# Two attentions with small heads recast from full-height products to products on 32-row strips

**Trace summary.** The page is one execution under the profiler, slowest core; times in us unless marked ns, Lnnn a source line. Parts: engine busy times, 40 slices in busy tenths (PEclk is TensorE's granted clock), DMA queues, the critical chain, the costliest instruction groups (busy, mean ns, idle before and its releaser), DMA issues. The chain is left out here.

```text
span 4110.4 us, 78160 instructions
## 1 busy us (share of the span) xinstructions
PE 3822.9 (93%) x24062; PEld 3109.8 (76%) x24062; DVE 2999.4 (73%) x5589; ACT 2836.1 (69%) x8427; POOL 832.0 (20%) x963
## 2 busy tenths in 40 slices
PE   7999989998999879997999998999989999879998
PEld 5888867775666546665888886988979999648777
DVE  5777748886999779995777775777745555547776
ACT  4666648887777657775655555666656666749998
POOL 2212110001555225551010101121212222000010
PEclk8999989999999979998999998999999999979999
DMA  3000000000000020000000000000000000000000
GB/s 80 0 0 0 0 26 16 11 5 8 1 0 0 0 47 0 0 0 16 8 15 9 8 0 7 0 0 0 0 1 1 0 0 0 1 11 11 11 11 21
DMA packets 70794, 33.33 MB, mean 8 GB/s; under 512 B 37000, under 2 KB 66064, under 8 KB 70544
## 3 DMA queue, kind: packets, MB, share of 16 engines
q1 hardware_dynamic: 70672, 31.83, 3.1%
HBM read 29.72 MB, written 2.10 MB: 8 GB/s over the span
## 5 line engine op out<-in xcount | busy, mean ns | idle before, releaser
L1534 DVE TENSOR_TENSOR f_h_lo<-f_h,f_h_hi 128x512 fp32r<-128x512 f32 x832 | 594.5, 717 | 173.5 <-ACT f_h_hi L1489 163.3
L1053 ACT ACTIVATE work_layers<-work_layers 128x128 f32<-128x128 f32 x1024 | 398.6, 390 | 211.2 <-DVE work_layers L1004 210.9
L1487 ACT ACTIVATE f_h<-pair,b 128x512 f32<-128x512 f32 x544 | 377.8, 695 | 74.9 <-PE pair L1390 50.4
L1489 ACT ACTIVATE f_h_hi<-pair,b 128x512 fp32r<-128x512 f32 x544 | 376.0, 691 | 0.0
L1388 PE MATMUL pair<-f_x_hi,f_w_hi 128*128 (+1 forms) x832 | 352.0, 423 | 13.9 <-DVE f_x_lo L1507 13.9
L1388 PE MATMUL bank<-f_h_hi,f_w_hi 128*128 128x512 f32 x832 | 326.7, 393 | 1.4 <-DVE f_h_lo L1534 1.0
L1390 PE MATMUL pair<-f_x_lo,f_w_hi 128*128 (+1 forms) x832 | 328.0, 394 | 0.0
L1389 PE MATMUL pair<-f_x_hi,f_w_lo 128*128 (+1 forms) x832 | 326.2, 392 | 0.0
L1390 PE MATMUL bank<-f_h_lo,f_w_hi 128*128 128x512 f32 x832 | 324.4, 390 | 0.0
L1389 PE MATMUL bank<-f_h_hi,f_w_lo 128*128 128x512 f32 x832 | 323.6, 389 | 0.0
L1479 ACT ACTIVATE f_silu<-pair 128x512 f32<-128x512 f32 x256 | 153.2, 598 | 221.2 <-PE pair L1390 221.1
(11 more groups left out here) (323 smaller groups left out, 9976.4 us busy)
## 6 DMA issues: line engine op xcount, KB each, us to landing
raw_experts<-in_L_ffn_W SPq DMA_DIRECT2D x16, 256.0 KB, 2.9
raw_experts<-in_L_ffn_We SPq DMA_DIRECT2D x16, 256.0 KB, 2.9
work_layer<-in_x SPq DMA_DIRECT2D x8, 256.0 KB, 3.5
work_layer<-in_ctx SPq DMA_DIRECT2D x8, 256.0 KB, 3.6
attn_weights<-in_mask_Bx1x1xS_ik SPq DMA_DIRECT2D x1, 2048.0 KB, 7.0
raw_experts<-in_L_ffn_w_gate SPq DMA_DIRECT2D x8, 256.0 KB, 2.8
raw_experts<-in_L_ffn_w_up SPq DMA_DIRECT2D x8, 256.0 KB, 3.3
raw_experts<-in_L_ffn_w_down SPq DMA_DIRECT2D x8, 256.0 KB, 3.8
```

The lines of the kernel that those rows point to most:

```text
L1053: ins = act.activation(probs[u.h][:, n, :], probs[u.h][:, n, :], ACT.Exp, bias=nb[u.h][:, n:n + 1], scale=a.s2, accum_out=sm[u.h][:, n:n + 1])
L1487: act.activation(slot(h, j % NH), HBANK[j], fn, bias=f.b1[:, at:at + 1]).then_inc(h_ready, 1)
L1489: act.activation(slot(hh, j), HBANK[j], fn, bias=f.b1[:, at:at + 1]).then_inc(hi_ready, 1)
L1534: dve.tensor_tensor(slot(hl, j), slot(h, j % NH), slot(hh, j).bitcast(F32), ALU.subtract).then_inc(lo_ready, 1)
```

**Timings so far.**

| | before |
|---|---|
| time, median of 3 | 4111.95 us (4107.07 to 4112.22) |
| profiled execution, its span | 4110.4 us |
| TensorE busy | 3822.9 us (93%) |
| VectorE busy | 2999.4 us (73%) |
| ScalarE busy | 2836.1 us (69%) |
| GpSimd busy | 832.0 us (20%) |
| DMA | 33.33 MB, mean 8 GB/s |

**Reference program.**

```python
def _L1_xattn_ref(q, k, v, mask, wq, bq, wk, bk, wv, bv, wo, bo):
    ...
    qh = _split_heads(q @ wq + bq)
    kh = _split_heads(k @ wk + bk)
    vh = _split_heads(v @ wv + bv)
    scale = 1.0 / jnp.sqrt(jnp.float32(DEPTH))
    logits = jnp.einsum('bhqd,bhkd->bhqk', qh, kh) * scale
    logits = logits + mask.astype(logits.dtype) * -1000000000.0
    attn = jax.nn.softmax(logits, axis=-1)
    out = jnp.einsum('bhqk,bhkd->bhqd', attn, vh)
    out = out.transpose(0, 2, 1, 3).reshape(q.shape[0], -1, D_MODEL)
    return out @ wo + bo
def _L2_xattn_ref(query, key_value, Wq, bq, Wkv, bkv, Wo, bo):
    ...
    scores = jnp.einsum('bhqd,bhkd->bhqk', q, k) * SCALE
    scores = jnp.where(mask, scores, jnp.finfo(scores.dtype).min)
    attn = jax.nn.softmax(scores, axis=-1)
    ...
x = x + jnp.tanh(g_xattn[1]) * _L1_xattn_ref(_layernorm(x, axis=-1), ctx_1024, ctx_1024, mask_Bx1x1xS2_ik0, ...)
...
x = x + jnp.tanh(g_xattn[2]) * _L2_xattn_ref(_layernorm(x, axis=-1), ctx_1024, ...)
```

**Patch.**

`attention_small` is written anew. Sixteen heads are laid out as four strips of 32 partitions with four heads in each: the queries and keys of four batches are projected at once, stored to DRAM, and loaded back with a head's 8 rows at the start of a strip. A score product of one head is then a product of 9 rows (10 with the key mask as a row) and 128 columns, in a strip. For each batch the scores are computed twice: once with queries on partitions, from which VectorE takes only the row maximum out of PSUM; the maxima are transposed and added to the queries as one more row; and once, "shifted", with keys on partitions and the maximum already subtracted, so that ScalarE's exponential writes the transposed probabilities directly. The values carry columns of ones, so the sums come out of the value product; results go to DRAM and back, and the division is done on four batches at once. In a step of the loop, a burst issues the scores of two strips of batch b+2 as one block of eight products, and then the shifted scores of the other two strips of batch b as the next. In layer 2 the band pattern is added by one bf16 product of 512 columns ahead of each group of four score products. The four low PSUM banks become one tensor, the scratch of this part of the program is larger, and the key mask is loaded once for 32 rows and stored to DRAM instead of being spread over all partitions.

```diff
-def attention_small(nc, k, name, a, loads=None):
-
-
-
-
-
-
-
...
+def attention_small(nc, k, name, a, masked=False, banded=False, loads=None):
+
+    D = a.hd
+    C, R = 4, 4
+    NG, GB = B // 4, 4
+    ROWS = D + (2 if masked else 1)
...
+    SCORES, SHIFTED, O, X = k.bank[0:3], k.bank[3:6], k.bank[6], k.bank[7]
...
+    PAIRS = ((0, 1), (2, 3))
+
+    def score_unit(b, j):
+        return R * b + j
+
+    def shift_unit(b, j):
+        return R * b + (j + 2) % R
+
+    def weights_ahead(b):
+        return (b + 5) // 4 if b % 4 == 3 and (b + 5) // 4 < NG else None
+
+    def values_ahead(b):
+        return (b + 3) // 4 if b % 4 == 1 and (b + 3) // 4 < NG else None
+
+    def finished(b):
+        return b // 4 - 1 if b % 4 == 2 and b >= 6 else None
+
+    def steps():
+        return range(-2, B + 1)
 
...
-            def spread_keys(b, h):
-
-                pool.wait_ge(k_ready, b + 1)
-                wait_past(pool, scores_done, 2 * (2 * b + h - 1))
-                pool.tensor_tensor(by_head(spread[h]), each(k_t, HU), over(k.head_rows[:, h * HU:(h + 1) * HU], P),
-                                   ALU.mult).then_inc(spread_done, 1)
-
-            def step(now, p1, p2, ended, later):
-                if p1:
-                    normalise(pool, p1, 1, rc1_done, norm1_done)
-                if later is not None and now:
-                    spread_keys(later, now.h)
-                if p1 and p1.h == 1 and now:
-                    copy_source(p1.b + 1)
-
...
+            def save_qk(g):
+                sp.wait_ge(q_evac, g + 1)
+                sp.wait_ge(k_evac, g + 1)
+                sp.dma_start(k.qk_d[g % 2], qkc[g % 2]).then_inc(qk_out, 16)
+
+            def spread_qk(g):
+                sp.wait_ge(qk_out, 16 * (g + 1))
+                if g >= 2:
+                    sp.wait_ge(st_done, R * GB * (g - 1))
+                for j in range(R):
+                    src = k.qk_d[g % 2, 32 * j:32 * j + 32, :].rearrange("(c e) (w t) -> e w c t", c=C, w=2)
+                    sp.dma_start(qkx[g % 2][32 * j:32 * j + D], src).then_inc(qk_in[g % 2], 16)
+                if masked:
+                    src = k.mask_d[g * GT:(g + 1) * GT].unsqueeze(0).unsqueeze(0).broadcast_to([R, C, GT])
+                    sp.dma_start(kx[g % 2][D + 1:P:32, :, :], src).then_inc(qk_in[g % 2], 16)
+
+            def save_o(g):
+                sp.wait_ge(o_ready, GB * (g + 1))
+                for j in range(R):
+                    dst = k.o_d[:, C * j:C * j + C, :, :].rearrange("w c e t -> w e c t")
+                    for w in range(2):
+                        rows = slice(32 * j + w * D, 32 * j + (w + 1) * D)
+                        sp.dma_start(dst[w], ox[rows]).then_inc(o_out, 16)
+
+            def load_o(g):
+                sp.wait_ge(o_out, 16 * 2 * R * (g + 1))
+                if g >= 1:
+                    sp.wait_ge(on_ready, g)
+                sp.dma_start(sc, k.o_d[1].rearrange("h e t -> (h e) t")).then_inc(s_in, 16)
+                sp.dma_start(oc, k.o_d[0].rearrange("h e t -> (h e) t")).then_inc(o_in, 16)
+
...
-            def scores(u):
-                pe.wait_ge(q_ready, u.b + 1)
-                pe.wait_ge(spread_done, u.n)
-                wait_past(pe, scores_read, 2 * (u.n - 2))
-                for part in range(2):
-                    cols = slice(part * GT, (part + 1) * GT)
-                    pe.matmul(S[u.h][:, cols], q_t, spread[u.h][:, cols], start=True, stop=True).then_inc(scores_done, 1)
-
-            def transpose(u, part):
-
-                pe.wait_ge(norm1_done if part else norm0_done, u.n)
-                for n in range(4):
-                    ins = pe.transpose(TR[part][:, n * P:(n + 1) * P], probs[u.h][:, 4 * part + n, :], k.ident[:, :])
-                ins.then_inc(tr_done, 1)
-
-            def multiply_values(u, ended):
-                pe.wait_ge(at_ready, 2 * u.n)
-                pe.wait_ge(v_ready, u.n)
-                if ended is not None:
-                    pe.wait_ge(out_read, ended + 1)
-                else:
-                    wait_past(pe, o_ready, u.n - 1)
-                for n in range(HU):
-                    ins = pe.matmul(Y[:, 0:P], v[u.h][:, n * P:(n + 1) * P], at_t[:, n * P:(n + 1) * P],
-                                    start=(n == 0), stop=(n == HU - 1))
+            held = {}
+
+            def claim(name, sem, count):
+                if name in held:
+                    pe.wait_ge(*held[name])
+                held[name] = sem, count
+
+            def project_q(g):
+                claim("O", q_evac, g + 1)
+                pe.matmul(O, a.wq, a.q_src[:, g * GT:(g + 1) * GT], start=True, stop=True).then_inc(q_done, 1)
+
+            def project_k(g):
+                claim("O", k_evac, g + 1)
+                pe.matmul(O, a.wk, a.kv_src[:, g * GT:(g + 1) * GT], start=True, stop=True).then_inc(k_done, 1)
+
+            def project_v(g):
+                claim("X", v_ready, g + 1)
+                for i in range(GB):
+                    ins = pe.matmul(X[:, i * P:(i + 1) * P], a.kv_src[:, (GB * g + i) * P:(GB * g + i + 1) * P], a.wv[:, 0:P],
+                                    start=True, stop=True)
+                ins.then_inc(v_done, 1)
+
+            def multiply_out(g):
+                claim("X", res_ready, g + 1)
+                pe.wait_ge(on_ready, g + 1)
+                pe.matmul(X, a.wo[:, 0:P], on, start=True, stop=True).then_inc(out_done, 1)
+
+            def head(bank, j, c, left, left_at, right, right_at):
+                rows = slice(32 * j, 32 * j + ROWS)
+                return pe.matmul(bank[:, c * P:(c + 1) * P], left[rows, c, left_at:left_at + P], right[rows, c, right_at:right_at + P],
+                                 start=not banded, stop=not banded or c == C - 1)
+
+            def burst(b, p):
+                fresh, old = b + 2, b
+                if fresh < B:
+                    if p == 0 and fresh % GB == 0:
+                        pe.wait_ge(qk_in[fresh // GB % 2], LOADS * (fresh // GB // 2 + 1))
+                    if score_unit(fresh, 2 * p) >= 2:
+                        pe.wait_ge(max_done, score_unit(fresh, 2 * p) - 1)
+                if old >= 0 and old < B:
+                    if p == 0:
+                        pe.wait_ge(qa_ready, old + 1)
+                    if R * old + 2 * p >= 2:
+                        pe.wait_ge(exp_done, R * old + 2 * p - 1)
+                if banded:
+                    for i in range(2):
+                        if fresh < B:
+                            pe.matmul(SCORES[score_unit(fresh, PAIRS[p][i]) % 3], k.identb[:, :], each(k.cantor_b[:, :], C),
+                                      start=True, stop=False)
+                        if 0 <= old < B:
+                            pe.matmul(SHIFTED[shift_unit(old, PAIRS[1 - p][i]) % 3], k.identb[:, :], each(k.cantor_b[:, :], C),
+                                      start=True, stop=False)
+                for c in range(C):
+                    for i in range(2):
+                        if fresh < B:
+                            j, g, at = PAIRS[p][i], fresh // GB, fresh % GB * P
+                            ins = head(SCORES[score_unit(fresh, j) % 3], j, c, qx[g % 2], at, kx[g % 2], at)
+                            if c == C - 1:
+                                ins.then_inc(s_done, 1)
+                for c in range(C):
+                    for i in range(2):
+                        if 0 <= old < B:
+                            j, g, at = PAIRS[1 - p][i], old // GB, old % GB * P
+                            ins = head(SHIFTED[shift_unit(old, j) % 3], j, c, kx[g % 2], at, qa[old % 2], 0)
+                            if c == C - 1:
+                                ins.then_inc(st_done, 1)
+
+            def turn_max(b):
+                claim("X", qa_ready, b + 1)
+                pe.wait_ge(max_done, R * (b + 1))
+                for c in range(C):
+                    ins = pe.transpose(X[:, c * P:(c + 1) * P], mx[b % 2][:, c, :], k.ident[:, :])
+                ins.then_inc(mt_done, 1)
+
+            def multiply_values(b):
+                claim("O", o_ready, b + 1)
+                pe.wait_ge(exp_done, R * (b + 1))
+                if b % GB == 0:
+                    pe.wait_ge(v_ready, b // GB + 1)
+                for c in range(C):
+                    for j in range(R):
+                        ins = pe.matmul(O[32 * j:32 * j + 2 * D, c * P:(c + 1) * P], vx[b // GB % 2][:, b % GB, C * j + c, :],
+                                        pt[shift_unit(b, j) % 8][:, c * P:(c + 1) * P], start=True, stop=True)
...
+            def head(bank, j, c, left, left_at, right, right_at):
+                rows = slice(32 * j, 32 * j + ROWS)
+                return pe.matmul(bank[:, c * P:(c + 1) * P], left[rows, c, left_at:left_at + P], right[rows, c, right_at:right_at + P],
+                                 start=not banded, stop=not banded or c == C - 1)
+
+            def burst(b, p):
```

(245 more changed lines are left out.)

187 lines of the change are left out of this document (72 added, 115 removed).

**After the run.** The edit cost 0.7% of the run time.

| | before | after |
|---|---|---|
| time, median | 4112.09 us | 4140.61 us (4133.78 to 4149.66) |
| ratio | | 1.007, 95% interval 1.005 to 1.0089 |
| span of the profiled execution | 4110.4 us | 4141.8 us |
| VectorE busy | 2999.4 us | 2518.9 us |
| ScalarE busy | 2836.1 us | 2504.4 us |

A forecast was written before the change was run, and what follows sets the result against it. TensorE was taken to bound both small attentions: 32 x (8.5 + 10.4) = 605 us, with 25 to 30 us per stage for ends 660 instead of 785, about 120 less: 3995 us, range 3890 to 4105 us.

The forecast's parts named there:

- the price of TensorE's work: In the two small attentions: TensorE, at durations from the kernel before, takes 8.5 us a batch, 10.4 with the banded products.
- strips overlap: Small attentions, TensorE: two 32-row strips overlap, 0.149 us a product, 4.8 us a batch; value products in column strips 1.5 us.
- the 7.9 before waits of the forecast: TensorE per batch, first small attention: score products 4.8 us, value products 1.5, transposes 0.6, projections 1.0.
- The work left to the other two engines: Small attentions, per batch: VectorE about 4.1 us for reductions, an addition and group work; ScalarE about 3.5 us.
- The wait for exponentials: Small attentions: the burst opening a step waits for the first exponential after the burst before it, about 0.6 us.
- The ends of the stages: Starts and ends of the two small attentions, with uncovered transfers through DRAM: some 25 to 30 us each.
- The rival named: Small attentions: strips do not overlap, products cost 0.244 us, 13.9 and 15.8 us a batch, 4340 us; no chance of its own.
- the chance of 0.13 for slower: Whole kernel: chance 0.13 of slower, beside 0.84 for faster and 0.03 for within 0.2%.

**Why the prediction was wrong.**

The prediction was 3995 us, some 120 us faster; the change made the kernel 28 us slower, 4140.6 us against 4112.1. For the two small attentions together 660 us were forecast. They took 813 us (399 and 413 from TensorE's first projection to the last addition), and 785 before (394 and 391), the figure that the prediction started from, although the stretches that it names (1010 to 1405 and 1500 to 1885 us) add up to 780.

- **The main cause is the granted TensorE clock.** The step that failed is the price of TensorE's work: the prediction took every duration from the kernel before, where the granted clock was 0.963 over the whole program and 0.99 in the first small attention, and had no term for another clock. After the change it was 0.54 in the first small attention and 0.74 in the second, though TensorE was busy 328 of 390 us in the first, 84%. With the score products taking all 32 rows of their strips instead of 9 or 10 (zeros in the added rows) a burst of sixteen took as long as with 9 or 10 at either level of the clock, but the clock of the first attention rose from 0.55 to 0.83 and the kernel took 4068.5 us, 72 us less than the changed one and 1.0% faster than the kernel before. With 256 full-height bf16 products of zeros added to the first attention, its clock rose to 0.80 and the stage took 399.6 us against 399.4 (the kernel 4149.3 us); with the 256 band products of the second attention left out, its clock fell from 0.73 to 0.54 and nothing was won (4143.9 us). Why the clock falls with these products is not shown.
- **That strips overlap was right, and better than forecast.** It was assumed that two 32-row strips in turn would cost 0.149 us a product, and the value products in column strips 1.5 us a batch. At the upper level of the clock the score products took 1.66 us for sixteen (0.104 each) and the value products 1.00 us. With two bursts of sixteen, four transposes, the value products and the batch's share of the projections, a batch would be 2 x 1.66 + 0.58 + 1.00 + 1.0 = 5.9 us of TensorE work in the first attention, against the 7.9 before waits of the forecast. At the lower level the same list is 2 x 3.04 + 1.04 + 1.85 + 2.0 = 11.0 us, and 32 of these with 44 us at the ends make 396 us: the first attention took 399 us, with a few stretches at the upper level and some waits that this leaves out. The sums are worked out from measured durations. The kernel before took 394 us there, which is why so large a change moved so little. The work left to the other two engines was forecast well: VectorE was busy for 121 us in the 390 (3.8 a batch, 4.1 forecast), ScalarE for 114 (3.5 and 3.5).
- **The gain of strips was there, and the busy share did not tell the clock.** At the upper level a full-height float32 product of 128 columns took 0.244 us, one on two strips in turn 0.104 us (2.3 times faster) and one on four strips in turn 1.10 / 16 = 0.069 us (3.5 times). The Trainium skill, "TensorEngine Tiling (Array Packing)", section "Theoretical Speedup", gives up to 4 times for a dimension of at most 32; the trace agrees. In 270 us of the first attention TensorE was busy for a share of 0.87 with the products of zeros added and of 0.90 without them, and the clock was 0.80 and 0.55. The Trainium skill, "TensorE: Matmul & The Clock Gate", section "What's actually happening", says that the gate on the clock follows how busy the engine has been. By the profile's busy share that does not come out here; the clock changed with the rows that the products take, with full-height products between them and with their order.
- **The block order had a price that the forecast did not weigh.** Eight products on two strips and then eight on two others leave half of the strips idle at a time. Taking turns over all four cut a burst from 3.04 to 2.01 us at the lower level and from 1.66 to 1.10 at the upper, and the kernel to 4062.9 us, 78 us less. The order raised the clock as well, from 0.55 to 0.60 in the first attention and from 0.73 to 0.84 in the second, so the two causes are not apart. The forecast had only assumed two strips, so this was not a step that failed in it, but it is a second cause of the measured slowness.
- **The wait for exponentials came out near its size by luck, and one behind it was missing.** The forecast had 0.6 us a batch for the first exponential behind a burst; the changed kernel shows 24.0 us of waits for exponentials in the first attention, 0.75 a batch. But 13.3 of them are two waits of 7.7 and 5.6 us in which ScalarE stood behind the store of the outputs to DRAM, a wait that the forecast did not have; the other thirteen add up to 10.7 us, 0.33 a batch. With score products of 32 rows the waits for exponentials were 69 us, and with the four-strip order besides 85 us: each fourth batch ScalarE stood up to 12.5 us behind the store, and this gave back part of what a faster TensorE won. With these two edits the kernel took 4023.9 us, and with a second output tile and a later inversion of the sums besides, 3923.3 us, 4.6% faster than before; the two small attentions then took 592 us (282 and 310), less than the 660 forecast. The low clock had hidden this wait: with the 32 rows alone the kernel took 4068.5 us, not 3995.
- **The ends of the stages were priced too low.** 25 to 30 us a stage were forecast; in the first attention TensorE had its first projection at 1002 us and its first score product at 1027, and the last addition came at 1402, 19 us after the last value products had ended near 1383: 44 us. In the second attention the first wait for the spread queries was 25.1 us: the store of the projected queries and keys was issued at 1515 us, right behind 18 loads for a later stage on the same queue. Moving those was not tried.
- **The rival named was the wrong one.** The strongest way to a slower kernel was said to be strips that do not overlap, at 4340 us. They did overlap, and the chance of 0.13 for slower had no clock in it.

**What to carry to other kernels.**

When full-height products are replaced by packed ones of few rows, read the granted clock of the stretch as a term of the sum of its own: price the TensorE work at both levels, and look whether it beats the kernel before at the lower level too. Rows that cost no time may be worth taking: 32 rows instead of 9 or 10, the others zero, gave 72 us for one constant. Let consecutive products take turns over all strips that are free, and once the engine gets fast, expect the next wait to come forward, here a single output buffer on its way through DRAM: in the first attention TensorE lost 13 us behind it when it was slow and most of 85 us when it was fast, and a second buffer with a later inversion took 101 us off the kernel.

**What the runs showed of the hardware that was not expected.**

- A TensorE that is busy 84 to 90% of the time can still be held near the lower level of the clock: 0.54 over 390 us with products of 10 rows on two strips at a time, and 0.54 over 220 us with products of 9; 0.83 over 270 us with the same products at 32 rows.
- The rows of a strip product cost no time: a burst of eight on two strips and eight on the two others took 3.03 us at the lower level and 1.65 at the upper with 32 rows, 3.04 and 1.66 with 9 or 10.
- Zeros were enough (data in their place were not tried): the added products, an identity by zeros, raised the clock from 0.55 to 0.80, and the added rows were zeros in one operand.
- Four bf16 products of 512 columns ahead of each burst of sixteen strip products brought 0.73 to 0.80, where bursts without them had 0.54 to 0.55.
- The order of the same products moved the clock: in the second attention, band products included, 0.73 over 220 us with eight on two strips and then eight on two others, 0.84 in turn over all four.
- In turn over four strips, a 128-column float32 product took 0.069 us at the upper clock and 0.126 us at the lower (2.01 us for sixteen), against 0.244 us for one of full height at the upper.
